# Third aggregation of a graph network: one-hot operations of VectorE in two pieces, with one fp32 operation behind each piece

### Which function is being tuned?

```python
x = _layernorm(x + _L0_gnn_ref(...), axis=-1)          # the first two aggregations
# third layer, W: [3, 128, 128]
src_feats = x[src]
msgs = 0
for r in range(3):
    t = src_feats @ W[r].T
    if r == 1:
        t = t * ((edge_weight + 1.0) * 0.5)[:, None]
    msgs = msgs + t * (edge_type == r)[:, None]
out = segment_sum(msgs, dst, num_segments=3125) + x
out = (out - running_mean) * rsqrt(running_var + 1e-5) * gamma + beta
x = _layernorm(x + relu(out), axis=-1)
```

### What was edited?

Each one-hot operation is made in two pieces along the key pairs: for `hots[1]` (6 pairs) 3 and 3, that is 768 elements each; for `hots[0]` (7 pairs) 4 and 3, that is 1024 and 768 elements. A step has now 24 pieces in place of 12 operations, and the same arithmetic. Behind each of the 12 pieces of `hots[1]` stands one destination. Behind the pieces of `hots[0]` stand in turn one destination (6 in all) and one of the five parts of the norm; the last piece has none behind it. The 18th destination, which releases TensorE's gathered tile, so moves from the end of the `hots[1]` stage to just ahead of the last piece of `hots[0]`.

```diff
--- before.py
+++ after.py
@@ -1168,30 +1168,36 @@
 
                     step(V.tensor_scalar(place_typ[r], records[:, :, KEYS:2 * KEYS], -float(r * TYPE_STEP), None, ALU.add))
 
-                def one_hot(d, h, n, fresh=False):
+                def one_hot(d, h, n, fresh=False, part=None):
 
                     w, at = SPLIT[h], h * SPLIT[0]
+                    first, end = ((0, w // 2), (0, (w + 2) // 4), ((w + 2) // 4, w // 2))[0 if part is None else part + 1]
+                    begins, ends = first == 0, end == w // 2
                     t = one(d * 2)
-                    hot = lambda v: hots[h][:, v, :].rearrange("p (g n c) -> p g n c", n=PLACES, c=2)
-                    col = lambda f: by_place(records[:, t, f * KEYS + at:f * KEYS + at + w], w // 2)
-                    typ = lambda r: by_place(place_typ[r][:, t, at:at + w], w // 2)
-                    places = every_place(place_again, w // 2)
+                    hot = lambda v: hots[h][:, v, :].rearrange("p (g n c) -> p g n c", n=PLACES, c=2)[:, first:end]
+                    col = lambda f: by_place(records[:, t, f * KEYS + at + 2 * first:f * KEYS + at + 2 * end], end - first)
+                    typ = lambda r: by_place(place_typ[r][:, t, at + 2 * first:at + 2 * end], end - first)
+                    places = every_place(place_again, end - first)
                     if n == 0:
-                        if not fresh:
+                        if begins and not fresh:
                             dve.wait_ge(block_built, d * KEYS + (at + w - KEYS))
-                        V.tensor_tensor(hot(4), places, typ(1), ALU.is_equal).then_inc(hot1_step, 1)
+                        made = V.tensor_tensor(hot(4), places, typ(1), ALU.is_equal)
                     if n == 1:
                         V.tensor_tensor(hot(0), places, col(0), ALU.is_equal)
                     if n == 2:
                         dve.wait_ge(hot1_step, d * 4 + (2 * h + 1))
-                        V.tensor_tensor(hot(3), hot(4), col(2), ALU.mult).then_inc(hot1_step, 1)
+                        made = V.tensor_tensor(hot(3), hot(4), col(2), ALU.mult)
                     if n == 3:
                         V.tensor_tensor(hot(1), places, col(1), ALU.is_equal)
                     if n == 4:
                         V.tensor_tensor(hot(2), places, typ(2), ALU.is_equal)
+                    if n in (0, 2) and ends:
+                        made.then_inc(hot1_step, 1)
                     if n == 5:
                         dve.wait_ge(hot1_step, d * 4 + (2 * h + 2))
-                        V.tensor_tensor(hot(4), hot(4), col(3), ALU.mult).then_inc(hots_made[h], 1)
+                        made = V.tensor_tensor(hot(4), hot(4), col(3), ALU.mult)
+                        if ends:
+                            made.then_inc(hots_made[h], 1)
 
                 def first_hots(i, k):
 
@@ -1215,16 +1221,16 @@
                 def one_hots_between(d, h, fill):
 
                     for n in range(6):
-                        one_hot(d, h, n)
-                        fill(n)
-
-                def destinations(q, u, part):
-
-                    for j in range(3 * part, 3 * part + 3):
-                        c = q * (2 * J) + (J + j)
-                        made = V.tensor_scalar(dst_t[:, u, j * P:(j + 1) * P], place_f, scales_in[:, one(c)],
-                                               scales_in[:, one(c + COLS)], ALU.is_equal, ALU.mult)
-                    if part == 5:
+                        for part in range(2):
+                            one_hot(d, h, n, part=part)
+                            fill(2 * n + part)
+
+                def destination(q, u, j):
+
+                    c = q * (2 * J) + (J + j)
+                    made = V.tensor_scalar(dst_t[:, u, j * P:(j + 1) * P], place_f, scales_in[:, one(c)],
+                                           scales_in[:, one(c + COLS)], ALU.is_equal, ALU.mult)
+                    if j == J - 1:
                         made.then_inc(dst_ready, 1)
 
                 nothing = lambda part: None
@@ -1300,13 +1306,20 @@
                     join_sums(d - 1)
                     if not (isinstance(d, int) and d < 3):
                         dve.wait_ge(tile_done, d - 2)
-                    one_hots_between(d, 1, lambda part: destinations(d - 1, u, part))
+                    one_hots_between(d, 1, lambda place: destination(d - 1, u, place))
                     norm_in(d - 1, 0)
+
+                    def behind(place):
+                        if place % 2 == 0:
+                            destination(d - 1, u, 12 + place // 2)
+                        elif place < 10:
+                            norm_in(d - 1, place // 2 + 1)
+
                     if isinstance(d, int) and d == PAIRS:
-                        for part in range(5):
-                            norm_in(d - 1, part + 1)
+                        for place in range(12):
+                            behind(place)
                     else:
-                        one_hots_between(d + 1, 0, lambda part: norm_in(d - 1, part + 1))
+                        one_hots_between(d + 1, 0, behind)
                     norm_out(d - 1)
 
                 one_hots_between(1, 0, nothing)
```

### What does the profiler show before the change?

One profiled execution on the slowest core, in us unless ns is written; L12 is line 12 of the kernel. 1 busy time (PEld: TensorE's weight loads), 2 busy tenths in 40 slices (PEclk: granted clock), 3 DMA queues, 4 the chain that ended last, 5 costly groups with the idle time before them and its releaser, 6 DMA issues.

```text
span 743.8 us, 18311 instructions
## 1 busy us (share of the span) xinstructions
PE 601.3 (81%) x5755; PEld 550.5 (74%) x5755; DVE 573.4 (77%) x1271; ACT 360.7 (48%) x1243; POOL 272.9 (37%) x277
## 2 busy tenths in 40 slices
PE   0052356689898899999999898898989898988995
PEld 0031155588888899989999688898989898988995
DVE  4799899999999965546798479777777778778672
ACT  5100011166666656643333675664666467555762
POOL 2454000000000000000000178777777777777772
PEclk9996655579999999999999999999999999999999
DMA  3600000010000011001411211212221221122121
GB/s 94 77 5 5 12 26 0 0 42 14 16 15 12 15 54 63 1 1 32 144 57 54 66 44 41 58 48 53 56 51 48 56 56 48 50 53 57 48 55 36
DMA packets 33707, 30.92 MB, mean 42 GB/s; under 512 B 14228, under 2 KB 29330, under 8 KB 33657
## 3 DMA queue, kind: packets, MB, share of 16 engines
q0 software_dynamic: 7936, 14.66, 8.1%
q1 hardware_dynamic: 20969, 15.29, 7.0%
q10 hardware_dynamic: 4752, 0.33, 0.5%
HBM read 20.90 MB, written 9.36 MB: 41 GB/s over the span
## 4 chain that ended last, share of the span: by engine, by line
PE 30%; POOL 26%; issue 19%; DVE 18%; DMA 2%; ACT 2%; SPq 1%; DVEq 1%; PEldq 0%; POOLq 0%; ACTq 0%
POOL big L641 26%; PE ps L1606 9%; PE ps L1493 4%; DVE pairs L1052 4%; PE ps L1617 2%; PE ps L1684 2%; DVE big L1024 2%; PE ps L1662 2%; PE ps L1591 1%; PE ps L1592 1%; DVE big L962 1%; PE ps L1556 1%; ACT big L678 1%; DMA big<-in_edges 1%; DVE big L963 1%
## 5 line engine op out<-in xcount | busy, mean ns | idle before, releaser
L691 ACT ACTIVATE big<-ps 125x125 f32<-125x125 f32 (+3 forms) x864 | 265.9, 374 | 102.0 <-PE ps L1520 43.6
L641 POOL DMA_INDIRECT big<-y_table,big x216 | 239.0, 1107 | 125.7 <-issue 125.7
L1662 PE MATMUL ps<-big,x_sb 125*128 125x125 f32 x650 | 125.3, 274 | 0.0
L588 POOL IOTA big<- 128x256 f16 (+4 forms) x6 | 4.7, 795 | 291.6 <-PE ps L1606 291.2
L1662 PEld LDWEIGHTS ps<-big,x_sb 125*128 125x128 f32 x650 | 97.5, 190 | 3.6
L1660 PE MATMUL ps<-big 125*128 125x250 f16 x338 | 91.5, 271 | 6.2 <-ACT big L691 6.2
L1646 PE MATMUL ps<-big 128*128 128x250 f16 x338 | 93.5, 280 | 0.6 <-ACT features L691 0.6
L1052 DVE TENSOR_TENSOR pairs<-slots 128x3584 bf16<-128x3584 f16 (+1 forms) x50 | 92.2, 1886 | 1.7 <-issue 1.5
L1661 PE MATMUL ps<-big 125*128 125x250 f16 x338 | 90.7, 268 | 0.0
L691 ACT ACTIVATE slots<-ps 128x125 f32<-128x125 f32 (+6 forms) x125 | 26.1, 247 | 112.8 <-PE ps L1493 108.1
L1606 PEld LDWEIGHTS ps<-pairs,big 125*125 (+1 forms) x625 | 69.4, 136 | 8.6 <-issue 3.9
(11 more groups left out here) (216 smaller groups left out, 1028.4 us busy)
## 6 DMA issues: line engine op xcount, KB each, us to landing
y_table<-features SPq DMA_DIRECT2D x25, 187.5 KB
big<-y_table,big POOLq DMA_INDIRECT x216
x_sb<-in_x SPq DMA_DIRECT2D x1, 1562.5 KB
means_dram<-slots SPq DMA_DIRECT2D x25, 62.5 KB
out<-big SPq DMA_DIRECT2D x12, 125.0 KB
pairs<-means_dram SPq DMA_DIRECT2D x1, 687.5 KB
slots_dram<-slots SPq DMA_DIRECT2D x1, 650.0 KB, 3.0
big<-slots_dram SPq DMA_DIRECT2D x1, 650.0 KB, 4.1
```

The source lines that it names most:

```text
L641: pool.indirect_dma_start(out=feat_t[:, u, j * F:(j + 1) * F], out_offset=None, in_=y_table, in_offset=bass.IndirectOffsetOnAxis(ap=idx_t[ ...
L691: copy = lambda o, a: nc.scalar.activation(o, a, ACT.Copy)
L1662: mm(ps[:, FULL:FULL + P], x1_self[:, u, :] if first else x_sb[:, b - 1, :], a1[:, at, :], start=first, stop=last).then_inc(block_used, 1)
```

### How long did it take before?

| what | value |
|---|---|
| time, median of three | 746.51 us |
| the profiled execution: its own time | 745.37 us |
| its span | 743.8 us |
| TensorE / VectorE / ScalarE / GpSimd busy, share of span | 81% / 77% / 48% / 37% |
| gathers (L641): count, busy, mean | 216, 239.0 us, 1107 ns |
| chain that ended last: GpSimd L641 | 26% of the span |
| TensorE starts of the gathered tile (L1684), last six | 607.24, 632.38, 657.63, 682.96, 707.48, 732.12 us |
| TensorE idle before L1684, until a gather had landed | 17.0 us in all, at 8 of 12 tiles |

### Faster or slower?

Change in run time: +0.82%.

| | median (lowest to highest) | ratio to before, 95% interval |
|---|---|---|
| kernel before, beside it | 746.53 us (745.0 to 751.3), 12 runs | |
| kernel after | 753.67 us (749.93 to 755.57), 12 runs | 1.0082 (1.006 to 1.0104) |

The change makes the kernel slower by 0.8%. The profiled execution took 750.85 us, with a span of 749.1 us against 743.8 before. It is one of the faster ones (seven of the twelve took 753.5 us or more), so it explains 5.3 us of the 7.1 between the medians.

A forecast was written before the change was run, and what follows sets the result against it. The prediction took GpSimd's unpaused row of gathers as the bound. A net -0.1 us per step, -1 over ten, and 0.3 once for the late 18th destination summed to about -0.5 us: 746.0 us, range 740 to 751.5.

The forecast's parts named there:

- GpSimd's row of gathers bounds the stage; TensorE alone would need 23.0 us of 25.25: Gathered tiles: GpSimd's gathers never pause, TensorE idles 2.21 us per tile; tiles start 25.25 us apart, TensorE needs about 23.0.
- In the stage with destinations 0.6 us per step is saved: `hots[1]` stage: period falls from 1.63 to 0.72 us, each gather waits 0.20, about 0.9 per step instead of 1.5.
- In the norm stage 0.5 us per step is lost, to 1.7: `hots[0]` stage: gathers lock to a 1.66 us cycle and wait 0.4 each, about 1.7 per step instead of 1.2.
- strongest way to the other side: Norm stage: a gather falling inside the first piece makes waits 2.3 us, 0.5 more per step, time about 751 us.
- A gather waits for fp16 operations, but not for fp32 ones: GpSimd beside VectorE: a gather waits out the fp16 operation under way, not fp32; one example took 0.38 us longer.
- The 18th destination comes about 1.9 us later and costs TensorE 0.3 us once near the end: Release of TensorE's gathered tile: the last destination comes about 1.9 us later, costing TensorE 0.3 us once near the end.

### Why was the prediction wrong?

The prediction was 746.0 us with 740 to 751.5 as its range; the kernel took 753.67, slower beyond the range. It named the right mechanism (gathers wait for VectorE, and their row sets the pace) and sized the waits wrongly in both stages: 0.1 us saved per step by its sum, 1.0 us lost by the traces.

**The main cause of the slowdown.** The 216 gathers run in one unbroken row on GpSimd (0.30 us between each and the next) and pace the third aggregation. A gather takes 0.945 us; one that starts while VectorE works on a one-hot operation (or on another operation with two inputs in SBUF) also waits for its end. The change put six destinations between the pieces of the stage with the norm and so made its cycle 1.66 us long, with VectorE busy in a piece of 1024 elements when the next gather comes back after 1.25 us. Most gathers there then wait 0.41 us, against 0.09 in the cycle of 1.34 us before, and the waits in these stages rose from 13.3 to 22.7 us. The stages in which VectorE makes `hots[1]` with a destination behind each piece gave back 4.6 us. In all, the gathers waited 40.2 us and not 34.9, and the span of the profiled execution grew by the same 5.3 us. With the same pieces, but the six destinations in a block where VectorE idles, the waits were 25.7 us (14.5 less) and the kernel took 737.5 us, 1.2% faster than before. With `hots[0]` made in whole operations again, a destination and a norm part behind each, it took 745.5 us.

**"GpSimd's row of gathers bounds the stage; TensorE alone would need 23.0 us of 25.25": right.** With 15 gathers in place of 18 per tile (the last three groups of matmuls read the features of the first three again) the kernel before took 721.3 us and its steps were 22.8 us long. But 25.25 us is one of the longer steps; they are 24.98 us long in the mean.

**"In the stage with destinations 0.6 us per step is saved": too much.** A gather's wait fell from 0.38 to 0.20 us as computed (length 1.14 us). But before the change the first two or three gathers of that stage had waited nothing, and after it at most one of the six did; in seven of the last ten steps the first one met a piece near its start and waited 0.45 to 0.53 us. Over the last ten steps the stage's waits went from 1.54 to 1.33 us: 0.2 saved.

**"In the norm stage 0.5 us per step is lost, to 1.7": this is the step that failed most.** The lock to the cycle was right (waits of 0.41 us, one gather per 1.66 us). Three things were missed. The waits before the change were taken as 1.2 us, which the dearer steps have; over the last ten steps they are 0.9. The first gather of the stage was taken to wait nothing: in four of the ten steps it did wait nothing, and the stage cost 1.6 to 1.8 us as forecast, but in the six others it was caught in one of the first two pieces (1.10 to 1.33 us long) and the stage cost 2.1 us or more. And in two of these six another gather waited 1.36 us, which made them 2.6. Over the last ten steps the stage cost 2.1 us, against 0.9 before: 1.2 lost. The prediction's strongest way to the other side, a first gather that falls inside the first piece, has the right cause with 2.3 us for the stage and 751 us. It bounded the range and stood outside the sum; with the waits before at 1.2 us and the 0.6 us saved in the other stage it too fell short. The ten steps together lost 10 us; 5 came back at the start of the aggregation, mostly since one gather there had waited 4.3 us in the kernel before and none did in the changed one. The prediction did not count on that; without it the loss would have been larger.

**"A gather waits for fp16 operations, but not for fp32 ones": wrong as a rule, though it gave nearly the right wait for each gather.** Over the five traces with all gathers, 562 of the 588 gathers that started within a fp16 operation waited just for what was left of it, within 0.06 us; 20 waited nothing, most of them in the last 0.1 us. But the norm parts with both inputs in SBUF are fp32 and made gathers wait too: 0.25 and 0.26 us where 0.29 and 0.30 were left. The norm parts that read PSUM made none of 32 gathers wait. One of each from the kernel before, L1267 with two inputs in SBUF and L1260 with one in PSUM:

```profile
471.98 0.42 DVE L1267 TENSOR_TENSOR big<-big 125x256 f32<-125x256 f32 x1
472.01 1.20 POOL L641 DMA_INDIRECT big<-y_table,big  x1 [0.30 <-issue]
...
520.32 0.29 DVE L1260 TENSOR_TENSOR big<-ps,x_sb 125x128 f32<-125x128 f32 x1 [3.70 <-PE ps L1630]
520.54 0.94 POOL L641 DMA_INDIRECT big<-y_table,big  x1 [0.30 <-issue]
```

Gathers that started in a destination with 0.18 us or more of it left waited nothing; those that started in its last 0.1 us often waited for the piece behind it. So the number of inputs in SBUF fits these traces and the type does not. Two things remain open: two gathers that started 0.04 us behind the start of L1267 waited nothing, and the last operation of the norm, with one input matrix in SBUF, held 25 of 30 gathers for 0.02 to 0.06 us. The Trainium skill, "SBUF — State Buffer", section "Who interferes with whom", states that an instruction of VectorE with two SBUF inputs contends with a GpSimd instruction that reads SBUF and that one with a single such input outside the two-port modes does not; the traces agree with that, but for the short waits just named. The same section tells of a probe in which tensor_tensor did not stall DMAs. Here it did stall the issue of indirect ones, for up to 4.3 us, and the measurement decides.

**"The 18th destination comes about 1.9 us later and costs TensorE 0.3 us once near the end": right in size, wrong in place.** In most steps it came later by far more than 1.9 us: it was done 14 to 16.6 us ahead of the gathered tiles from the second to the eleventh before, and 0.1 to 3.7 us ahead of them after. In the changed kernel TensorE waited for it once, 0.22 us at the eighth of the twelve tiles; at the last tile, near the end, it came 10.7 us early. Where TensorE and not the gathers sets the pace it cost more: with 15 gathers per tile steps were 23.05 us in the changed kernel and 22.77 in the one before, 0.28 us in nearly every step (724.5 us against 721.3). With the late destinations moved forward in one block and 15 gathers it was 721.5 us, so the 12 more instructions of VectorE a step cost nothing there.

**Not settled.** The other executions of the changed kernel took up to 755.6 us, and only the profiled one has a trace. More waits of 1.36 us might explain them, but no trace shows it, and 1.8 us of the 7.1 between the medians stay without a cause. TensorE's clock fell to 1.2 GHz behind idle times of 3.5 to 3.6 us at four tiles. In the traces that is not seen in the time: the span less the gathers' waits is 708.9 us here, 708.9 in the kernel before with three such falls, and 709.0 without any, with the six destinations in a block.

### What carries over to other kernels?

Where GpSimd issues gathers in an unbroken row beside VectorE, the sum of the gathers' waits is the cost. Compare VectorE's cycle with the gather's own period: a gather that takes 1.25 us locks to the first end of a blocking operation behind that, so a cycle of 1.41 us (or two of 0.72) costs 0.16 (or 0.20) per gather, and one of 1.66 or 1.70 us costs 0.41 or 0.45. Try operations that don't block in one stretch in which VectorE idles, rather than spread as gaps (here six of 18 destinations so placed took 16 us off the changed kernel), and work out where the first gather of each stage falls, as that may weigh as much as the locked ones.

### What did the runs show of the hardware that I had not expected?

- Most gathers get in at the border between two blocking operations of VectorE, even without a gap: of 114 gathers that started in a fp16 operation with another operation of two SBUF inputs right behind it, 109 went on by its end. Five did not. Among them, in the kernel after two waited 1.36 us, and in the kernel before one took 5.27 us, through four fp16 operations and the fp32 norm parts between them. The two others took 4.8 us, in the two kernels with pieces and no destination in the stage with the norm. All five got in at last ahead of an operation with one SBUF input (the two of the kernel after ahead of a destination, the others ahead of bn_stats, L1277 before and L1283 in the kernels with pieces). What makes a gather miss a border is open. Here is the one of before, with VectorE beside it:

```profile
447.54 1.08 DVE L1182 TENSOR_TENSOR big<-big 128x1792 f16<-128x1792 f16 x1
448.54 0.28 DVE L1267 TENSOR_TENSOR big<-big 125x128 f32<-125x128 f32 x1
448.74 1.08 DVE L1184 TENSOR_TENSOR big<-big 128x1792 f16<-128x1792 f16 x1
...
451.15 1.08 DVE L1189 TENSOR_TENSOR big<-big 128x1792 f16<-128x1792 f16 x1
452.15 0.28 DVE L1277 BATCH_NORM_STATS2 stats<-big 125x6 f32<-125x128 f32 x1
```

```profile
447.78 5.27 POOL L641 DMA_INDIRECT big<-y_table,big  x1 [0.30 <-issue]
```

- The waiting is one-sided here. In the changed kernel pieces of 768 elements started 0.47 us ahead of the next operation, in the median, both where a gather was under way as they began (136 pieces) and elsewhere.
- Some hundredths of a microsecond may decide. With one and two destinations in turn behind the pieces of `hots[1]`, gathers started some 0.03 us before a double gap ended and waited 0.45 us each for the piece behind it; the kernel took 754.55 us. With the same operations, but one destination behind each piece and the other six in a block, it took 737.5.
